# Weights of unrotated dimensions as a scale on turned queries, and rotation in place

## Chip, cores and metric

The kernel runs on the 8 cores of one Trainium2 chip, all with the same program. The metric is the device time of the slowest core in microseconds (us). Engines: PE (TensorE), DVE (VectorE), ACT (ScalarE), POOL (GpSimd), SP (SyncE, which issues the DMAs here).

## What is computed

One layer on x of 4 x 1024 x 256: attention times a gate, added to x.

```python
xn = layernorm(x)
q  = rope(rmsnorm(xn @ Wq + bq, qn_w))            # 16 heads of D = 128
lk = rope(rmsnorm(xn @ Wlk + blk, kn_w)); lv = xn @ Wlv + blv
ck = rope(rmsnorm(entries @ Wk + bk, kn_w)); cv = entries @ Wv + bv   # one entry per 4 tokens
sparse = softmax over the 8 best of q @ ck.T / sqrt(D), times cv
local  = softmax over the last 128 keys and the own one, q @ lk.T / sqrt(D), times lv
out = x + (((sparse + local) / 2) @ Wo + bo) * silu(fwht(silu(xn @ W1.T) * (xn @ W3.T)) @ W2.T)
```

`rmsnorm(x, w)` is x / rms(x) * w over the 128 dimensions of a head. `rope` rotates the first 64 of them (ROT = 64, in two halves of 32) by an angle of the token's position, and leaves the other 64 as they are. The norm weights of queries (`qn_w`) and keys (`kn_w`) are vectors of 128.

## The kernel before

Each batch element is shared by two cores; a core has 512 query tokens (4 tiles of 128) and 640 key tokens (5 tiles). The 16 heads go in 4 groups of 4 heads, so that a group's projection is a 128 x 512 tile. A *unit* is one such tile of keys or queries: 20 of keys and 16 of queries, 36 in all, numbered from 0 in the order of the list `CHAIN`. The main loop has a step for each head of each query tile: 64 heads, and some steps more at its end.

A unit passes these stages, with the lead in steps that `AHEAD` gives before its turn: PE projects (`project`, L1098); DVE adds the bias and writes y (`add_bias`, L813); ACT squares y (`squares`, L569) and DVE sums the squares (L818); ACT makes the norm factor (`factors`); POOL rotates (`rotate`, L444 to L450); for keys POOL multiplies by the factor (`k_scale`, L458); PE turns the four heads into PSUM (`turn_heads`, L1135); ACT writes the high half in 16 bits (`high`, L614) and DVE the low half, as the difference (`low`, L828).

`rotate` has three POOL operations. L444 multiplies all of y (128 x 512) by a table that holds weight times cosine for the first 64 dimensions of each head and the weight alone for the others, and writes another tile, `rot`. L447 multiplies the swapped halves (128 x 256) by weight times sine. L450 adds the two on the first 64 dimensions of `rot`. ACT fills the weight columns of that table (`plain_columns`, L727).

A head's attention: PE's scores; DVE's best eight (L850), masked local scores (L852), marking of the best (L860), a shift (L866, on a 128x2 tile) and for the head two before it the selection (L873), the guarded sums (L879, on a 128x2 tile) and their reciprocal (L883); ACT's exponentials (L621, L623) and its scaling of the sparse part (L630); POOL's scaling of the local part (`scale`, L469); PE's turn of the probabilities (L1166) and their product with the values (L1183).

Every engine has its own queue in program order, written out by hand; between engines and for every dependency inside one there are semaphores. In a step POOL scales the head three before (L469), then does `k_scale`, `rotate`, the low parts of the next weights (`weights_low`, L429), and in some steps a butterfly of the Hadamard transform on a 128 x 1024 tile (L494, L496). ACT does: its own scale, the exponentials, norm factors, the weights' high parts (L562), what comes out of PE's jobs of the step, then `squares`, then the copy of turned probabilities (L672). DVE does: selection and scores, then the jobs of the step (`add_bias`, `low` and others), then the sums of squares. The loops over jobs come from `timetable()`; the order in which PE takes three PSUM banks is that of its jobs.

Before the loop there are the layer norm, the logits of the entries' weights on DVE (`row_logits`, L918, whose result PE takes at L1213), the first five units, five tiles of the feed-forward part, and the entries' keys (`rotate_entries` on DVE).

Of the kernel before, what the change touches and what calls it, by code (L numbers as in the profile page):

```python
# [21 lines left out]
P = 128  # L22
# [39 lines left out]
def layout(parts):  # L62

    at, out = 0, {}
    for name, width in parts:
# [6 lines left out]
                      ("wkv", KC * 2 * D), ("bv", D), ("bo", HID), ("bvt", NH)))  # L72
# [80 lines left out]
def program(nc, x, xown, wqkv, qkb, wo, w1t, w3t, w2t, small, consts, spread, tables, masks, out):  # L153
    ctx = ExitStack()
    with ctx:
# [26 lines left out]
        tabc, tabs = sb("tabc", [P, TAB, D], F32), sb("tabs", [P, TAB, ROT], F32)  # L182
# [12 lines left out]
        YB, SB, FB, RB = 3, 2, 4, 4  # L195
# [4 lines left out]
        rot = sb("rot", [P, RB, HG, D], F32)  # L200
        rot2 = sb("rot2", [P, HG, 2, HALF], F32)
# [11 lines left out]
        also, _ = layout((("tables", (KT + ET + QT) * 3 * HALF), ("y", C), ("sq", C), ("t1", C), ("t2", ET * ROT), ("r", ET),  # L213
# [73 lines left out]
        had_step, had_done = sem("had_step"), sem("had_done")  # L287
        bv_done = sem("bv_done")
# [136 lines left out]
        def _(pool):  # L425
# [6 lines left out]
            def rotate(n):  # L432
                kind, _, j, _ = CHAIN[n]
                tab = (TAB_Q if kind == QRY else TAB_K) + j
                if n < len(UNIT):
                    pool.wait_ge(tabq_ready if kind == QRY else tabk_ready, 3)
# [12 lines left out]
                pool.wait_ge(rot_parts, 2 * n + 2)  # L449
                pool.tensor_tensor(to[:, :, 0:ROT], to[:, :, 0:ROT], rot2[:, :, :, :].rearrange("p h a d -> p h (a d)"),  # L450
                                   ALU.add).then_inc(rotated, 1)

            def k_scale(n):

                pool.wait_ge(fac_done, n + 1)
                pool.wait_ge(rotated, n + 1)
                to = rot[:, n % RB, :, :]
                pool.tensor_tensor(to, to, per_head(rk[:, n % FB, :]), ALU.mult).then_inc(k_scaled, 1)  # L458
# [57 lines left out]
            pool.memset(ones_f[:, :], 1.0).then_inc(set_done, 1)  # L516
            pool.memset(prob[:, :, :], 0.0).then_inc(set_done, 1)
# [37 lines left out]
        def _(act):  # L555
# [44 lines left out]
            def high(n):  # L600
# [13 lines left out]
                act.activation(to, bank_of(TURN, n)[:, :].rearrange("p (h d) -> p h d", h=HG), ACT.Copy).then_inc(hi_done, 1)  # L614
# [124 lines left out]
            act.wait_ge(small_in, 16)  # L739
            plain_columns(TAB_K, KT + ET, "kw", tabk_ready)  # L740
# [11 lines left out]
            plain_columns(TAB_Q, QT, "qw", tabq_ready)  # L752
# [3 lines left out]
            act.activation(bvh[:, :], par("bvt"), ACT.Copy, scale=0.5).then_inc(bv_done, 1)  # L756
            copy_entries()
# [10 lines left out]
            compressed_values()  # L768
            high(2)
# [33 lines left out]
        def _(dve):  # L803
            def add_bias(n):
# [15 lines left out]
            def low(n):  # L820
# [5 lines left out]
                else:  # L826
                    h, l = kh[:, :, j * P:j * P + P], kl[:, :, j * P:j * P + P]
                dve.tensor_tensor(l, bank_of(TURN, n)[:, :].rearrange("p (h d) -> p h d", h=HG), h,  # L828
                                  ALU.subtract).then_inc(lo_done, 1)
# [134 lines left out]
            def rotate_entries():  # L964
                dve.wait_ge(ck_sq, 1)
                dve.tensor_reduce(c_s[:, :], c_sq[:, :, :], AX.X, ALU.add).then_inc(ck_step, 1)
                dve.wait_ge(tabk_ready, 3)
                dve.tensor_tensor(c_t1[:, :, :], c_y[:, :, :], tabc[:, TAB_E:TAB_E + ET, :], ALU.mult).then_inc(ck_step, 1)
# [5 lines left out]
                dve.tensor_tensor(c_t1[:, :, 0:ROT], c_t1[:, :, 0:ROT], c_t2[:, :, :], ALU.add).then_inc(ck_step, 1)  # L974
                dve.wait_ge(ck_rstd, 1)
                dve.wait_ge(ck_step, 5)
                dve.tensor_tensor(c_t1[:, :, :], c_t1[:, :, :], per_head(c_r[:, :], ET), ALU.mult).then_inc(ck_step, 1)
# [115 lines left out]
        def _(pe):  # L1093
# [33 lines left out]
            def turn_heads(n):  # L1127
# [6 lines left out]
                for h in range(HG):  # L1134
                    ins = pe.matmul(bank_[:, h * P:h * P + P], rot[:, n % RB, h, :], ident, start=(h == 0),  # L1135
                                    stop=(h == HG - 1), is_transpose=True)
# [106 lines left out]
            def turn_compressed():  # L1243
                pe.wait_ge(ck_step, 6)
                for e in range(ET):
                    ins = pe.matmul(T[:, 0:C], c_t1[:, e, :], natural[:, e, :], start=(e == 0), stop=(e == ET - 1))
                ins.then_inc(ck_turned, 1)
# [207 lines left out]
```

## Time and profile before

| what | us |
|---|---|
| median of 3 runs | 340.17 (339.5 to 340.58) |
| the profiled execution | 340.74 |
| its span on the slowest core, core 1 | 339.0 |
| the other cores' spans | 332.6 to 338.6 |
| busy on core 1: PE, DVE, ACT, POOL | 309.3, 238.6, 229.3, 201.2 |

The span runs from the first to the last instruction of a core. Busy time is the time that an engine's instructions cover; a waiting engine isn't busy, but an instruction that has begun and is held up counts as busy. PE's matmuls and weight loads are told apart in the profile, as PE and PEld. The profile's line numbers are those of the kernel before.

### The profile page before, as it was taken

Reading aid. Unit: us, or ns where it says so; the run is one execution under the profiler, and the core shown is the slowest. Engines: PE = TensorE matmul, PEld = TensorE weight load, DVE = VectorE, ACT = ScalarE, POOL = GpSimd, SP = SyncE. Lnnn points to the kernel's source line nnn. Section 1 sums busy time; section 2 is a strip of 40 time slices with the busy share of each in tenths; the row PEclk is TensorE's granted clock in tenths of the full one; section 3 lists DMA queues with packets and bytes.
Section 4 is the critical chain, followed back from the end, with each engine's and each line's share of the span. In section 5 each row is a group of like instructions: output and inputs, shape, how many; then the busy total and the mean of one; then the engine's idle time right before and its main releaser. Section 6 shows DMA issues by size and latency. Waiting matters only on the chain.

```text
span 339.0 us, 6838 instructions; the slowest of 8 cores (332.6 to 339.0 us)
## 1 busy us (share of the span) xinstructions
PE 309.3 (91%) x2110; PEld 249.9 (74%) x2110; DVE 238.6 (70%) x880; ACT 229.3 (68%) x610; POOL 201.2 (59%) x271
## 2 busy tenths in 40 slices
PE   8398978879999999998898989899999999999874
PEld 8287864657888887786787857578877887988763
DVE  0878546688785858576889799957697668564541
ACT  1244645689697868695877678859797666774650
POOL 2228533998846664748798989874686545232130
PEclk9789998999999999999999999999999999999999
DMA  6994260213200200126000100210000000000000
GB/s 165 314 322 151 64 246 3 62 34 94 64 0 3 63 2 0 33 64 218 2 2 15 48 3 5 86 36 2 2 3 0 2 0 3 1 2 15 3 16 30
DMA packets 6563, 18.43 MB, mean 54 GB/s; under 512 B 608, under 2 KB 2784, under 8 KB 6016
## 3 DMA queue, kind: packets, MB, share of 16 engines
q1 hardware_dynamic: 6528, 18.00, 16.4%
q8 instruction: 17, 0.28, 0.4%
q14 instruction: 18, 0.15, 0.1%
HBM read 17.47 MB, written 0.52 MB: 53 GB/s over the span
## 4 chain that ended last, share of the span: by engine, by line
PE 67%; DVE 17%; ACT 7%; issue 4%; DMA 2%; POOL 1%; DVEq 0%; ACTq 0%; POOLq 0%
PE proj L1098 14%; PE context L1183 12%; PE proj L1308 8%; PE proj L1287 7%; PE score L1098 7%; PE turn L1166 5%; PE proj L1298 4%; PE proj L1135 3%; DVE den L879 3%; DMA wof<-x 2%; DVE ss L818 2%; ACT pt L672 2%; DVE nm L866 2%; DVE ctx_f L840 1%; DVE y L813 1%
## 5 line engine op out<-in xcount | busy, mean ns | idle before, releaser
L469 POOL TENSOR_SCALAR prob<-prob,rden 128x256 f32<-128x256 f32 x64 | 30.6, 478 | 78.9 <-DVE rden L883 71.2
L444 POOL TENSOR_TENSOR rot<-y,tabc 128x512 f32<-128x512 f32 x36 | 45.8, 1271 | 27.9 <-DVE y L813 23.6
L672 ACT ACTIVATE pt<-turn 128x512 f32<-128x512 f32 (+1 forms) x64 | 34.6, 541 | 36.4 <-PE turn L1166 36.4
L1183 PEld LDWEIGHTS context<-pt,cvf 128*128 128x128 f32 x192 | 29.3, 190 | 16.7 <-ACT pt L672 12.7
L1183 PE MATMUL context<-pt,cvf 128*128 128x128 f32 x192 | 33.3, 283 | 7.2 <-DVE ctx_f L840 4.4
L1183 PE MATMUL context<-pt,vf 128*128 128x128 f32 x256 | 39.0, 275 | 0.0
L623 ACT ACTIVATE prob<-sloc,nm,rq 128x256 f32<-128x256 f32 x64 | 38.4, 599 | 0.0
L850 DVE MAX8 st<-score 128x8 f32<-128x224 f32 (+3 forms) x64 | 22.1, 346 | 20.0 <-PE score L1098 20.0
L1166 PE MATMUL turn<-cs,prob 128*128 128x128 f32 x224 | 34.9, 273 | 0.0
L1183 PEld LDWEIGHTS context<-pt,vf 128*128 128x128 f32 x256 | 33.7, 192 | 0.0
L429 POOL TENSOR_TENSOR wcl<-wst,wch 128x512 f16<-128x512 f32 x24 | 27.8, 1162 | 8.8 <-ACT wch L562 8.8
L1308 PE MATMUL proj<-wof,ctx_f 128*128 128x256 f32 x128 | 30.5, 381 | 2.1 <-DVE ql L828 1.2
L1098 PE MATMUL proj<-wch,xnh 128*128 128x512 f16 x80 | 30.8, 385 | 0.6 <-DVE ql L828 0.6
L1098 PE MATMUL proj<-wcl,xnh 128*128 128x512 f16 x80 | 30.6, 383 | 0.0
L1098 PE MATMUL proj<-wch,xnl 128*128 128x512 f16 x80 | 30.6, 382 | 0.0
L621 ACT ACTIVATE score<-score,nm,rq 128x224 f32<-128x224 f32 (+3 forms) x64 | 29.9, 467 | 0.7 <-DVE nm L866 0.7
L1287 PE MATMUL proj<-xqf,stage 128*128 128x256 f32 x128 | 30.3, 381 | 0.0
L1308 PEld LDWEIGHTS proj<-wof,ctx_f 128*128 128x128 f32 x128 | 24.0, 190 | 7.5 <-DVE ql L828 1.7
L630 ACT ACTIVATE prob<-prob,rden 128x224 f32<-128x224 f32 (+3 forms) x64 | 27.9, 436 | 1.0 <-DVE rden L883 1.0
L450 POOL TENSOR_TENSOR rot<-rot 128x256 f32<-128x256 f32 x36 | 26.3, 730 | 2.8
L569 ACT ACTIVATE sq<-y 128x512 f32<-128x512 f32 x36 | 22.5, 625 | 7.8 <-DVE y L813 7.8
L1287 PEld LDWEIGHTS proj<-xqf,stage 128*128 128x128 f32 x128 | 24.1, 190 | 4.2
(154 smaller groups left out, 852.3 us busy)
## 6 DMA issues: line engine op xcount, KB each, us to landing
wst<-wqkv SPq DMA_DIRECT2D x12, 512.0 KB, 3.8
qkb_in<-qkb SPq DMA_DIRECT2D x8, 256.0 KB, 3.2
wof<-wo SPq DMA_DIRECT2D x1, 2048.0 KB, 8.2
stage<-w1t SPq DMA_DIRECT2D x1, 1024.0 KB, 15.4
stage<-w3t SPq DMA_DIRECT2D x1, 1024.0 KB, 17.2
stage<-w2t SPq DMA_DIRECT2D x1, 1024.0 KB, 6.1
wof<-x SPq DMA_DIRECT2D x1, 640.0 KB, 7.4
w2f<-tables SPq DMA_DIRECT2D x1, 528.0 KB, 13.4
```

What stands on the lines that cost most here:

```text
L429: pool.tensor_tensor(wcl[:, g % 2, a, k, :], wst[:, a, k, :], wch[:, g % 2, a, k, :], ALU.subtract).then_inc(w_lo[a], 1)
L444: pool.tensor_tensor(to, of, over_heads(tabc[:, tab, :]), ALU.mult).then_inc(rot_parts, 1)
L469: pool.tensor_scalar(prob[:, h, C:W], prob[:, h, C:W], rden[:, h, 1:2], 1.0, ALU.mult, ALU.mult).then_inc(p_ready, 1)
L621: act.activation(SC[m % 3][:, 0:ns], SC[m % 3][:, 0:ns], EXP, bias=nm[:, i, 0:1], scale=rq[:, q % QB, h:h + 1])
L623: act.activation(prob[:, h, C:W], sloc[:, i, :], EXP, bias=nm[:, i, 1:2], scale=rq[:, q % QB, h:h + 1], accum_out=den[:, i, 1:2]).then_inc ...
L630: act.activation(prob[:, h, 0:ns], prob[:, h, 0:ns], ACT.Copy, scale=rden[:, h, 0:1]).then_inc(psc_ready, 1)
L672: act.activation(pt[:, i, 0:cols], T[:, 0:cols], ACT.Copy).then_inc(pt_ready, 1)
L1098: ins = pe.matmul(out_, l, r, start=start and n == 0, stop=stop and n == 2)
L1166: ins = pe.matmul(T[:, n * P:n * P + P], prob[:, h, b * P:b * P + P], ident, start=(n == 0), stop=(n == len(blocks) - 1), is_transpose=True)
L1183: ins = pe.matmul(X[:, h * P:h * P + P], v, pt[:, i, cols], start=(n == 0), stop=(n == len(jobs) - 1))
L1287: ins = pe.matmul(bank_[:, i * HW:i * HW + HW], w[:, k, hcol], xqf[:, k, rows], start=(k == 0), stop=(k == KC - 1))
L1308: ins = pe.matmul(bank_[:, 0:HID], ctx_f[:, q % 2, h, :], wof[:, q // QT * HG + h, :], start=(h == 0), stop=(h == HG - 1))
```

## The change

The weights of the 64 unrotated dimensions no longer act on y. In a score both sides have them as a factor, so their product `qn_w * kn_w` acts on the queries alone, after these have been turned and each dimension lies on its own partition: `plain_w` is a column of 128 values, 1 for the rotated dimensions and that product for the others. Local keys and the entries' keys have no such weight any more. `rotate` multiplies only the first 64 dimensions, into a small tile `rot1`, and its add writes back into y; `rot` is gone. So the add has to wait for the squares, and a tile of y is overwritten only when PE has turned it; there are 6 such tiles instead of 3.

```diff
-        tabc, tabs = sb("tabc", [P, TAB, D], F32), sb("tabs", [P, TAB, ROT], F32)
+        tabc, tabs = sb("tabc", [P, TAB, ROT], F32), sb("tabs", [P, TAB, ROT], F32)
+        plain_w = sb("plain_w", [P, 1], F32)
-        YB, SB, FB, RB = 3, 2, 4, 4
+        YB, SB, FB = 6, 2, 4
-        rot = sb("rot", [P, RB, HG, D], F32)
-        rot2 = sb("rot2", [P, HG, 2, HALF], F32)
+        rot1, rot2 = sb("rot1", [P, HG, ROT], F32), sb("rot2", [P, HG, 2, HALF], F32)
...
                 pool.wait_ge(biased, n + 1)
-                if n >= RB:
-
-                    pool.wait_ge(proj_done, PLACE[TURN, n - RB] + 1)
-                of, to = y[:, n % YB, :, :], rot[:, n % RB, :, :]
+                of = y[:, n % YB, :, :]
                 if n:
                     pool.wait_ge(rotated, n)
-                pool.tensor_tensor(to, of, over_heads(tabc[:, tab, :]), ALU.mult).then_inc(rot_parts, 1)
+                pool.tensor_tensor(rot1[:, :, :], of[:, :, 0:ROT], over_heads(tabc[:, tab, :]),
+                                   ALU.mult).then_inc(rot_parts, 1)
...
                 pool.wait_ge(rot_parts, 2 * n + 2)
-                pool.tensor_tensor(to[:, :, 0:ROT], to[:, :, 0:ROT], rot2[:, :, :, :].rearrange("p h a d -> p h (a d)"),
+                pool.wait_ge(squared, n + 1)
+                pool.tensor_tensor(of[:, :, 0:ROT], rot1[:, :, :], rot2[:, :, :, :].rearrange("p h a d -> p h (a d)"),
                                    ALU.add).then_inc(rotated, 1)
...
+            pool.memset(plain_w[0:ROT, :], 1.0).then_inc(plain_one, 1)
...
+                if kind == QRY:
+                    act.activation(to, of, ACT.Copy, scale=plain_w[:, 0:1]).then_inc(hi_done, 1)
+                else:
+                    act.activation(to, of, ACT.Copy).then_inc(hi_done, 1)
...
-            def plain_columns(first, count, w, done):
-
-                act.activation(tabc[:, first:first + count, ROT:D], over_heads(par(w)[:, ROT:D], count),
-                               ACT.Copy).then_inc(done, 1)
+            def plain_weights():
+
+                rows = slice(ROT, D)
+                act.activation(plain_w[rows, :], par("qwt", rows), ACT.Copy, scale=par("kwt", rows)).then_inc(plain_done, 1)
...
                 if n >= YB:

-                    dve.wait_ge(squared, n - YB + 1)
-                    dve.wait_ge(rotated, n - YB + 1)
+                    dve.wait_ge(proj_done, PLACE[TURN, n - YB] + 1)
...
+                if kind == QRY:
+
+                    if n == UNIT[QRY, 0, 0]:
+                        dve.wait_ge(plain_one, 1)
+                        dve.wait_ge(plain_done, 1)
+                    dve.scalar_tensor_tensor(l, of, plain_w[:, 0:1], h, ALU.mult, ALU.subtract).then_inc(lo_done, 1)
+                else:
+                    dve.tensor_tensor(l, of, h, ALU.subtract).then_inc(lo_done, 1)
...
-                dve.tensor_tensor(c_t1[:, :, :], c_y[:, :, :], tabc[:, TAB_E:TAB_E + ET, :], ALU.mult).then_inc(ck_step, 1)
+                dve.tensor_tensor(c_t1[:, :, :], c_y[:, :, 0:ROT], tabc[:, TAB_E:TAB_E + ET, :],
+                                  ALU.mult).then_inc(ck_step, 1)
```

ACT's two `plain_columns` ahead of the loop are gone, and one `plain_weights` comes in behind the late constants; the two vectors that it reads are two more columns of those constants. `k_scale`, `turn_heads` and the entries' keys work in y in the same way.

## Rows read from the trace of the kernel before

**Rows 1.** The page's head: span, busy time by engine, and the chain's shares.
```profile
span 339.0 us, 6838 instructions; the slowest of 8 cores (332.6 to 339.0 us)
...
PE 309.3 (91%) x2110; PEld 249.9 (74%) x2110; DVE 238.6 (70%) x880; ACT 229.3 (68%) x610; POOL 201.2 (59%) x271
...
PE 67%; DVE 17%; ACT 7%; issue 4%; DMA 2%; POOL 1%; DVEq 0%; ACTq 0%; POOLq 0%
```

**Rows 2.** Windows: stretch, its length, busy us by engine: PE, PEld, DVE, ACT, POOL.
```profile
100.00:140.00 40.00, 39.97 (x281) 33.04 (x280) 29.70 (x126) 32.44 (x90) 24.75 (x37) 1.00 0.05 14
140.00:220.00 80.00, 74.51 (x535) 57.71 (x532) 68.42 (x242) 61.26 (x166) 66.42 (x81) 1.00 0.15 49
```

**Rows 3.** One line's instructions, each: ns at least, median, most; first and last start.
```profile
L444 POOL TENSOR_TENSOR rot<-y,tabc x36: 1261/1271/1282, 25.7 to 283.3; 128x512 f32<-128x512 f32 x36
...
L879 DVE TENSOR_SCALAR den<-den x64: 156/168/2330, 67.9 to 325.7; 128x2 f32<-128x2 f32 x64
...
L866 DVE TENSOR_SCALAR nm<-st,nrq x64: 201/210/2153, 58.5 to 323.0; 128x2 f32<-128x2 f32 x64
```

**Rows 4.** Timeline, 203 to 205 us: start us, us, engine, line, what [idle before].
```profile
203.44 0.72 POOL L447 TENSOR_TENSOR rot<-y,tabs 128x256 f32<-128x256 f32 x1
203.53 0.67 DVE L879 TENSOR_SCALAR den<-den 128x2 f32<-128x2 f32 x1
204.55 0.51 DVE L866 TENSOR_SCALAR nm<-st,nrq 128x2 f32<-128x2 f32 x1
```

**Rows 5.** Timeline, 25.5 to 31 us.
```profile
25.66 1.27 POOL L444 TENSOR_TENSOR rot<-y,tabc 128x512 f32<-128x512 f32 x1 [5.43 <-DVE y L813]
26.03 1.18 DVE L918 CUSTOM_DVE_ANT_0 wof<-wof,sml 128x256 f32<-128x256 f32 x1
...
27.75 0.41 DVE L918 CUSTOM_DVE_ANT_0 wof<-wof,sml 128x256 f32<-128x256 f32 x1
...
28.91 1.26 POOL L444 TENSOR_TENSOR rot<-y,tabc 128x512 f32<-128x512 f32 x1 [0.17 <-POOL rot L450]
...
28.96 1.50 DVE L918 CUSTOM_DVE_ANT_0 wof<-wof,sml 128x256 f32<-128x256 f32 x1
...
30.52 0.65 PE L1213 MATMUL context<-wof,cs 128*32 128x8 f32 x8 [1.00 <-DVE wof L918]
```

**Rows 6.** Chain that ended last, 54 to 60 us: start us, us, what.
```profile
55.72 1.27 POOL rot L444
...
59.81 0.30 PE proj L1135
```

**Rows 7.** Timeline, 67 to 70 us.
```profile
67.51 1.27 POOL L444 TENSOR_TENSOR rot<-y,tabc 128x512 f32<-128x512 f32 x1 [0.17 <-POOL rot L450]
67.89 0.91 DVE L879 TENSOR_SCALAR den<-den 128x2 f32<-128x2 f32 x1
...
68.98 0.63 ACT L569 ACTIVATE sq<-y 128x512 f32<-128x512 f32 x1
...
69.56 0.72 POOL L450 TENSOR_TENSOR rot<-rot 128x256 f32<-128x256 f32 x1
```

**Rows 8.** Waits of PE: who waited for whom, us in total, times, longest.
```profile
PE proj L1098 <- DVE ql L828: 0.6, 1, 0.6
```

**Rows 9.** Timeline, 285 to 291 us.
```profile
285.37 0.73 POOL L450 TENSOR_TENSOR rot<-rot 128x256 f32<-128x256 f32 x1
...
289.87 0.61 ACT L569 ACTIVATE sq<-y 128x512 f32<-128x512 f32 x1
```

**Rows 10.** Timeline, 190 to 195 us.
```profile
190.75 0.48 POOL L469 TENSOR_SCALAR prob<-prob,rden 128x256 f32<-128x256 f32 x1
...
194.72 0.49 PE L1166 MATMUL turn<-cs,prob 128*128 128x128 f32 x3
```

**Rows 11.** Groups by shape: line, engine, what xcount | busy us, mean ns | idle before.
```profile
L645 ACT ACTIVATE f_th<-f_th,ones_f 128x256 f32<-128x256 f32 x16 | 8.2, 511 | 0.5
...
L647 ACT ACTIVATE f_th<-f_th 128x256 f32<-128x256 f32 x16 | 6.7, 418 | 0.5
```

More of the change, by code:

```diff
@@ L212, in program @@
         early_wof = wof[:, :, :].rearrange("p h d -> p (h d)")
-        also, _ = layout((("tables", (KT + ET + QT) * 3 * HALF), ("y", C), ("sq", C), ("t1", C), ("t2", ET * ROT), ("r", ET),
+        also, _ = layout((("tables", (KT + ET + QT) * 3 * HALF), ("y", C), ("sq", C), ("t1", ET * ROT), ("t2", ET * ROT), ("r", ET),
                           ("s", ET)))
@@ L287, in program @@
         had_step, had_done = sem("had_step"), sem("had_done")
+        plain_one, plain_done = sem("plain_one"), sem("plain_done")
         bv_done = sem("bv_done")
@@ L435, in rotate @@
                 if n < len(UNIT):
-                    pool.wait_ge(tabq_ready if kind == QRY else tabk_ready, 3)
+                    pool.wait_ge(tabq_ready if kind == QRY else tabk_ready, 2)
                 pool.wait_ge(biased, n + 1)
-                if n >= RB:
-                    pool.wait_ge(proj_done, PLACE[TURN, n - RB] + 1)
-                of, to = y[:, n % YB, :, :], rot[:, n % RB, :, :]
+                of = y[:, n % YB, :, :]
                 if n:
                     pool.wait_ge(rotated, n)
-                pool.tensor_tensor(to, of, over_heads(tabc[:, tab, :]), ALU.mult).then_inc(rot_parts, 1)
+                pool.tensor_tensor(rot1[:, :, :], of[:, :, 0:ROT], over_heads(tabc[:, tab, :]),
+                                   ALU.mult).then_inc(rot_parts, 1)
                 halves = of[:, :, 0:ROT].rearrange("p h (a d) -> p h a d", a=2)
@@ L456, in k_scale @@
                 pool.wait_ge(rotated, n + 1)
-                to = rot[:, n % RB, :, :]
+                to = y[:, n % YB, :, :]
                 pool.tensor_tensor(to, to, per_head(rk[:, n % FB, :]), ALU.mult).then_inc(k_scaled, 1)
@@ L613, in high @@
                     to = kh[:, :, j * P:j * P + P]
-                act.activation(to, bank_of(TURN, n)[:, :].rearrange("p (h d) -> p h d", h=HG), ACT.Copy).then_inc(hi_done, 1)
+                of = bank_of(TURN, n)[:, :].rearrange("p (h d) -> p h d", h=HG)
+                if kind == QRY:
+                    act.activation(to, of, ACT.Copy, scale=plain_w[:, 0:1]).then_inc(hi_done, 1)
+                else:
+                    act.activation(to, of, ACT.Copy).then_inc(hi_done, 1)
             def exps(m):
@@ L756, in _ @@
             act.activation(bvh[:, :], par("bvt"), ACT.Copy, scale=0.5).then_inc(bv_done, 1)
+            plain_weights()
             copy_entries()
@@ L768, in _ @@
             compressed_values()
+            act.wait_ge(plain_one, 1)
+            act.wait_ge(plain_done, 1)
             high(2)
@@ L973, in rotate_entries @@
                 dve.wait_ge(ck_step, 4)
-                dve.tensor_tensor(c_t1[:, :, 0:ROT], c_t1[:, :, 0:ROT], c_t2[:, :, :], ALU.add).then_inc(ck_step, 1)
+                dve.tensor_tensor(c_y[:, :, 0:ROT], c_t1[:, :, :], c_t2[:, :, :], ALU.add).then_inc(ck_step, 1)
                 dve.wait_ge(ck_rstd, 1)
                 dve.wait_ge(ck_step, 5)
-                dve.tensor_tensor(c_t1[:, :, :], c_t1[:, :, :], per_head(c_r[:, :], ET), ALU.mult).then_inc(ck_step, 1)
+                dve.tensor_tensor(c_y[:, :, :], c_y[:, :, :], per_head(c_r[:, :], ET), ALU.mult).then_inc(ck_step, 1)
             def compressed_low():
@@ L1245, in turn_compressed @@
                 for e in range(ET):
-                    ins = pe.matmul(T[:, 0:C], c_t1[:, e, :], natural[:, e, :], start=(e == 0), stop=(e == ET - 1))
+                    ins = pe.matmul(T[:, 0:C], c_y[:, e, :], natural[:, e, :], start=(e == 0), stop=(e == ET - 1))
                 ins.then_inc(ck_turned, 1)
@@ L1425 @@
               "wcmp": rep(a("Wcmp")), "bcmp": rep(a("bcmp")), "bk": rep(a("bk")), "wkv": wkv, "bv": rep(a("bv")),
-              "bo": rep(a("bo")), "bvt": a("blv").reshape(NH, P).T}
+              "bo": rep(a("bo")), "bvt": a("blv").reshape(NH, P).T,
+              "qwt": a("qn_w").reshape(D, 1), "kwt": a("kn_w").reshape(D, 1)}
     shared = {
```

12 lines of the change are left out of this document (4 added, 8 removed).

## The prediction

> **What bounds the kernel now.** I read the head of the page first. The profiled execution took 340.74 us, of which 339.0 us is the span of the slowest core; PE is busy 91% of it, and the chain that ended last runs 67% over PE, 17% over DVE, 7% over ACT and 1% over POOL [rows 1]. So taking work off POOL is worth nothing by itself. It counts where POOL's work stands in the chain, or where it holds up an engine that does. Next the stretches [rows 2]: from 100 to 140 us PE has no idle time at all (39.97 of 40.00 us), so nothing done there can help, but neither can that stretch swallow a gain made before it. From 140 to 220 us PE is idle for 5.5 of 80 us while DVE and POOL are at 68.4 and 66.4: here DVE sets the pace. Then the single lines [rows 3]. The first multiply of a rotation, L444, always takes 1.27 us. DVE's two small operations on a 128x2 tile behave otherwise: L879 takes 0.168 us at the median and 2.33 at most, L866 0.21 and 2.15. The timeline says why: the long ones begin while a POOL instruction is running and end when it ends. At 203.53 L879 takes 0.67 us beside POOL's L447 (203.44 to 204.16) [rows 4]. The same goes for DVE's L918, which reads two tiles in SBUF: it takes 0.41 us alone and 1.18 and 1.50 us beside L444 [rows 5]. So POOL's rotation, nearly absent from the chain by name, stands in it as lengthened DVE instructions.
>
> **The change, part by part.** *Rotation on POOL.* Of its three operations the first halves, from 128x512 to 128x256. What it will read is as strided as what L447 reads, so I price it by L447: 0.73 instead of 1.27 us, 0.54 less in each of 36 units [rows 3, 4]. Bounds: nothing (if the stride alone made the time) and 0.64 (an exact half). In all POOL loses 19.4 us, and I count only what of it reaches the chain, in order of time.
>
> (a) Row logits, 26 to 31 us. L918 at 26.03 waits for the first L444 (25.66 to 26.93), the last one, at 28.96, for the second L444 (28.91 to 30.17), and PE stands idle for 1.00 us until it is done [rows 5]. With 0.73 us, the first L444 ends at 26.39, L918 and all behind it on both engines comes 0.54 earlier, the second L444 begins near 28.37 and ends at 29.10, and the last L918 ends some 0.3 us after that, near 29.4 instead of 30.46. That is 1.06, but PE is ready only 1.00 us earlier. I take 0.95; bounds 0.54 (only one of the two helps) and 1.00.
>
> (b) The first key tile of the loop. The chain passes y, L444 at 55.72 for 1.27 us, L447, L450 and the scaling, and PE waits for it until 59.81 [rows 6]. This saves 0.54 in full: the new wait for the squares is over here, as ACT squares a tile in 0.6 us right after y in this part, while POOL needs 1.46 us for its two multiplies. Bounds 0 and 0.54. The entries' own multiply on DVE also loses half its columns; under 0.2 us, left out.
>
> (c) 67.89: L879 takes 0.91 us beside L444 of unit 6, 0.74 over its median [rows 3, 7]. In the new kernel both multiplies of that unit are over by 67.4, as the queue before them is over 1 us shorter, and the add waits for the squares, which end at 69.61 [rows 7]. PE waits 0.6 us for the DVE copy behind it [rows 8], so 0.60; bounds 0 and 0.74.
>
> (d) 200 to 221 us, DVE in the chain throughout. Unit 24 costs L879 0.67-0.17 = 0.50 and L866 0.51-0.21 = 0.30 [rows 3, 4]; units 25 and 26 repeat the pattern at 212 and 219 us with 0.68 and 0.64. The three make 2.1 us. The stall by L447 goes, because L447 ends 0.54 earlier. Not all is kept: the add comes later and meets something else on DVE, and what is queued behind it on POOL (the scale L469, the key scaling, the weights' low parts, the butterflies) moves up to 1 us later and meets other DVE operations as it did before. I keep half, 1.05; bounds 0 and 2.1.
>
> *The new wait.* POOL's add writes into y, so it waits until ACT has squared it. Before, the add began at 69.56 while squares ran 68.98 to 69.61; in the last unit it began at 285.37 and the squares at 289.87 [rows 7, 9]. In 29 of the 36 units (6 to 35, counted from 0, but for 22) the squares end after the add could begin, by 0.5 to 5.7 us. So POOL stands still there, with the next heads' scale L469 behind it. Who waits for that? PE's turn of the probabilities, and it comes 3.5 us after L469's end even at the tightest place (L469 at 190.75+0.48, turn at 194.72) [rows 10], where unit 22, the one before it on POOL, doesn't wait at all, and 5 to 11 us after it elsewhere. Also ACT's scaling of the other half of the same probabilities stands behind the same squares in its own queue. Price on PE: none; if that cover were gone, up to 5.7 us a unit. While POOL waits it holds nothing that DVE needs.
>
> (e) *Weights as a pointer scale.* The 16 query copies on ACT and the 16 subtractions on DVE get a per-partition operand. ACT's logarithm with such a bias takes 511 ns, the exponential of the same tile without one 418 [rows 11]: 0.09 us dearer. On DVE I find 0.04 (L866, which has such an operand, 0.21; L879, which hasn't, 0.17 [rows 3]). Only the subtractions in the chain count, some four (69, 156, 205 and 220 us); with ACT's share about 0.1 us each, so 0.4 lost. Bounds 0 and 16 x 0.13 = 2.1. The Trainium skill (ScalarE: Activation LUTs, What ACT_TABLE_LOAD costs) puts a pointer operand at about 93 ns, so 1.5 us of ACT in all; by that rule, with every one in the chain and nothing for DVE, the sum would be 1.1 us worse. The pair of rows gives the same 93 ns.
>
> *At nothing:* two copies of table columns leave ACT before 36 us, where PE sets the pace; one small memset, one 64-row copy and two columns of a late load come in. Six y buffers for three: the tile that is overwritten was turned over 20 us earlier in every unit.
>
> Sum: 0.95+0.54+0.60+1.05-0.40 = 2.74 us. Against the profiled execution's own 340.74 that is 338.0; it stood 0.57 above the median of the runs, 340.17, so I forecast 337.4. In the likeliest case the ends are 335.8 (all terms at their best bounds: 4.4) and 339.0 (a at its lower bound, c nothing, d by a quarter: 1.2).
>
> **The rivals.**
> *More than that.* POOL idles where it used to hold DVE: all of d and c are kept, and one of the long hits that made the maxima of L879 and L866, by the butterflies, falls beside them. For it: these two take 0.4 us of some 4 us a step, so most of the time POOL's work meets neither. Against it: the butterflies' places are chance, and can as well be met once more. 0.95+0.54+0.74+2.1-0.4 = 3.9, and 0.7 of a butterfly's 2.1: 4.6, so 335.5.
> *Nothing comes of it.* Head gains stand, c and d come to nothing, and e is paid fully on ACT: 0.95+0.54-1.49 = 0: 340.2. To this case I add that the halved multiply costs as much as the whole one. Against it: the 100 to 140 us stretch hands on every head gain, and L447 shows the price.
> *Slower: the postponed add.* The place is 140 to 220 us, where 11 units are rotated and DVE sets the pace. The add used to follow its multiplies at once; now it begins at a time that ACT sets, and whatever small DVE operation it meets waits up to its 0.73 us. If it meets one in 8 of 11 units, that is 5.8 us new for 2.1 old; less a, b and c, plus e: +2.0: 342.2. It decides from about 5 full meetings of 11. For it: POOL and DVE are both over 80% busy there. Against it: a step of some 4 us has only two such moments, so an add of 0.73 us meets one in about a third of the cases and for half its length. The Trainium skill (SBUF: State Buffer, two separate sides) says of the port pair that the two share that whoever comes first holds it for the whole instruction; by that rule a late add costs DVE at most its own 0.73 us, and the trace agrees in that L447, as long, never cost L879 more than that by itself.
>
> **How the numbers follow.** Forecast 0.56, more 0.19, nothing 0.14, slower 0.11. A change under 0.3%, 1.0 us, can't be told from none here. The forecast's case lies almost wholly beyond that: faster 0.75, same 0.14, slower 0.11. The range reaches from the larger gain's time to the no-change case's: 335.4 to 340.1.
>
> **What would show it.** a: the last L918 under 1.0 us, and no idle PE before L1213. b: PE's wait before the turn at 59.8 us shorter by 0.5. c, d: L879's busy time falls by over 5 us, and its long ones no longer stand beside L447. The wait: POOL idle before the add, in most units, and PE's turns still not waiting for L469. e: query copies at 0.67 against key copies at 0.58 us. It would be wrong if L879 and L866 lose little, or if new long ones beside the add appear between 140 and 220 us.

## The result, and the profile after

The changed kernel takes 334.77 us, the median of 9 runs (334.05 to 337.42), against 340.34 us for 10 runs of the kernel before: a ratio of 0.985, with a 95% interval of 0.9826 to 0.9874. It is faster, as forecast, but by 5.6 us where 2.7 were forecast, and 334.77 lies below the low end of the range, 335.4. The prediction had the sign and most of the places right, and the size wrong. Some runs of either kernel are disturbed, with the cores of a die at a lower granted clock and the time several per cent longer, and such runs count in no ratio or interval here. The profiled execution took 335.28 us, with a span of 333.5.

The head of the page after, to be held against [rows 1]:

```profile
span 333.5 us, 6811 instructions; the slowest of 8 cores (329.3 to 333.5 us)
...
PE 307.5 (92%) x2110; PEld 248.9 (75%) x2110; DVE 238.8 (72%) x880; ACT 229.9 (69%) x609; POOL 181.0 (54%) x272
...
PE 73%; DVE 12%; ACT 8%; issue 4%; DMA 2%; POOL 0%; DVEq 0%; ACTq 0%; POOLq 0%
```

POOL lost 20.2 us of busy time, DVE lost none (238.6 to 238.8), and yet it is DVE's share of the chain that fell, from 17% to 12%. DVE does as much as before, but less of it where something waits for it. The windows over the stretch in which DVE set the pace [rows 2] say the same (columns as there: PE, PEld, DVE, ACT, POOL, then the granted clock):

```profile
140.00:220.00 80.00, 75.30 (x544) 58.96 (x543) 67.96 (x239) 62.10 (x166) 59.98 (x81) 1.00 0.16 52
```

PE does 0.8 us more work in the same 80 us.

The lines themselves after, by source (ns at least, median, most), against [rows 3]. L890 is what L879 was, L877 what L866 was, and L442 what L444 was:

```profile
L442 POOL TENSOR_TENSOR rot<-y,tabc x36: 719/728/742, 25.5 to 277.8; 128x256 f32<-128x256 f32 x36
...
L890 DVE TENSOR_SCALAR den<-den x64: 158/217/1899, 64.9 to 320.3; 128x2 f32<-128x2 f32 x64
...
L877 DVE TENSOR_SCALAR nm<-st,nrq x64: 200/209/2158, 56.5 to 317.5; 128x2 f32<-128x2 f32 x64
```

The multiply takes 0.73 us in all 36 units, as priced. The two small DVE operations did not get away. By form, with busy us and mean ns of one behind the bar (before, L879 stood at 25.8 us and 403 ns, L866 at 22.0 and 344):

```profile
L877 DVE TENSOR_SCALAR nm<-st,nrq 128x2 f32<-128x2 f32 x64 | 24.9, 389 | 0.0
L890 DVE TENSOR_SCALAR den<-den 128x2 f32<-128x2 f32 x64 | 22.8, 356 | 0.1
L840 DVE TENSOR_TENSOR kl<-proj,kh 128x512 f16<-128x512 f32 x20 | 13.7, 689 | 6.5 <-ACT kh L619 6.3
L838 DVE SCALAR_TENSOR_TENSOR ql<-proj,plain_w,qh 128x512 f16<-128x512 f32 x16 | 12.0, 748 | 3.3 <-ACT qh L617 3.1
L619 ACT ACTIVATE kh<-proj 128x512 f16<-128x512 f32 x20 | 11.5, 581 | 0.0
L617 ACT ACTIVATE qh<-proj,plain_w 128x512 f16<-128x512 f32 x16 | 10.7, 671 | 0.0
```

Together the two lost 0.1 us (47.8 to 47.7). Key and query copies stand one under the other here, and show the price of the pointer scale: 671 against 581 ns on ACT, 748 against 689 on DVE.

The waits after (us in total, times, longest):

```profile
POOL y L450 <- ACT sq L570: 67.9, 27, 5.9
POOL prob L469 <- DVE rden L894: 31.0, 20, 4.9
...
PE proj L1147 <- POOL y L458: 0.7, 1, 0.7
```

The new wait is the longest of the whole kernel, 67.9 us of POOL's time, and no wait of PE names L469 or what comes after it. The only one of PE for POOL in the loop is 0.7 us, at its first key tile (there was one of 1.8 us there before; a wait of 1.1 us for a constant at the very start stands in both kernels).

The timeline after, of several stretches (start us, us, engine, line, what, then the idle time before it), to be held against [rows 5] at 25 to 30 us and [rows 7] at 63 to 67 us:

```profile
25.51 0.73 POOL L442 TENSOR_TENSOR rot<-y,tabc 128x256 f32<-128x256 f32 x1 [5.21 <-DVE y L817]
25.88 0.64 DVE L929 CUSTOM_DVE_ANT_0 wof<-wof,sml 128x256 f32<-128x256 f32 x1
...
28.22 0.73 POOL L442 TENSOR_TENSOR rot<-y,tabc 128x256 f32<-128x256 f32 x1 [0.17 <-POOL y L450]
28.26 0.96 DVE L929 CUSTOM_DVE_ANT_0 wof<-wof,sml 128x256 f32<-128x256 f32 x1
...
29.30 0.65 PE L1225 MATMUL context<-wof,cs 128*32 128x8 f32 x8
...
64.46 0.73 POOL L446 TENSOR_TENSOR rot<-y,tabs 128x256 f32<-128x256 f32 x1
64.89 0.33 DVE L890 TENSOR_SCALAR den<-den 128x2 f32<-128x2 f32 x1
...
66.06 0.62 ACT L570 ACTIVATE sq<-y 128x512 f32<-128x512 f32 x1
66.83 0.73 POOL L450 TENSOR_TENSOR y<-rot 128x256 f32<-128x256 f32 x1 [1.65 <-ACT sq L570]
...
187.18 2.36 POOL L494 TENSOR_TENSOR stage<-stage 128x1024 f32<-128x1024 f32 x1
187.47 2.16 DVE L877 TENSOR_SCALAR nm<-st,nrq 128x2 f32<-128x2 f32 x1
...
215.55 1.13 PE L1284 MATMUL proj<-stage,cs 128*128 128x512 f32 x2 [0.97 <-DVE ql L838]
```

The last row-logit operation takes 0.96 us instead of 1.50, and PE's L1225 has no idle time left before it, where L1213 had 1.00. At 64.89 the maximum takes 0.33 instead of 0.91 us. The add begins 0.15 us after the squares' end (66.83 against 66.68). At 187 us a butterfly, L494, holds L877 for 2.16 us: the longest hits are beside POOL's longest instructions, as they were before. The last row is PE's idle time at 215 us, 0.97 us, which only two of the eight cores have; it comes up below.

**Where the 5.6 us came from.** I cut both traces at PE's turns (T2 is the turn of unit 2, the units counted from 0) and took the medians over the cores. PE's idle time before the row logits' turn: 1.00 to 0 us, and 0.14 in the entries' part behind it. T2 to T3: 7.41 to 6.94. T3 to T5: 14.08 to 13.46. T6 to T15, the stretch where PE never waits: 70.09 in both. T15 to T17: 18.04 to 17.36. T19 to T21: 14.17 to 13.34. T21 to T23: 16.35 to 16.57. T23 to T25: 19.79 to 18.45 at the median, 19.29 on two cores, the slowest one among them, which have the 0.97 us shown above where the others have none. From T25 to the end the two are the same within 0.05. There is one more difference, in how the cores stand to one another. Before, six of the eight cores have a stretch at the lower of PE's two clocks (granted 0.5, so 1.2 GHz instead of 2.4) between the row logits and the entries' turn, and it costs each 1.67 us (20.53 us from the one turn to the other, against 18.86). After, it begins there on one core of eight, and a second core is still in an earlier one when the logits' turn begins. From the slowest core of before (core 1) to the slowest after (core 6) the span fell by 5.5 us: logits 1.06, table 0.14, T2 to T3 0.47, T3 to T5 0.62, T15 to T25 1.8, half-clock stretches 1.2 (core 1 had one too, a little later), and about 0.2 in how the first transfers came in.

### The profile page after: what moved, and what is told of

It reads as the page before. It is cut to its first block, busy times and chain, and to the rows that moved or that the text cites. A ratio compares the mean times of both kernels' runs of the same rounds, so it can differ in the third digit from the quotient of the medians.

```text
span 333.5 us, 6811 instructions; the slowest of 8 cores (329.3 to 333.5 us)
## 1 busy us (share of the span) xinstructions
PE 307.5 (92%) x2110; PEld 248.9 (75%) x2110; DVE 238.8 (72%) x880; ACT 229.9 (69%) x609; POOL 181.0 (54%) x272
## 4 chain that ended last, share of the span: by engine, by line
PE 73%; DVE 12%; ACT 8%; issue 4%; DMA 2%; POOL 0%; DVEq 0%; ACTq 0%; POOLq 0%
PE proj L1110 16%; PE context L1195 13%; PE proj L1320 9%; PE score L1110 8%; PE proj L1299 7%; PE turn L1178 6%; PE proj L1310 4%; PE proj L1147 3%; DMA wof<-x 2%; ACT pt L677 2%; DVE ss L822 2%; DVE ctx_f L851 1%; PE proj L1284 1%; ACT f_th L650 1%; DVE nm L877 1%
## 5 line engine op out<-in xcount | busy, mean ns | idle before, releaser
L450 POOL TENSOR_TENSOR y<-rot 128x256 f32<-128x256 f32 x36 | 26.3, 731 | 69.2 <-ACT sq L570 67.9
L469 POOL TENSOR_SCALAR prob<-prob,rden 128x256 f32<-128x256 f32 x64 | 30.6, 479 | 31.2 <-DVE rden L894 31.0
L442 POOL TENSOR_TENSOR rot<-y,tabc 128x256 f32<-128x256 f32 x36 | 26.2, 729 | 24.0 <-DVE y L817 14.7
```

The source lines that it names most:

```text
L450: pool.tensor_tensor(of[:, :, 0:ROT], rot1[:, :, :], rot2[:, :, :, :].rearrange("p h a d -> p h (a d)"), ALU.add).then_inc(rotated, 1)
L469: pool.tensor_scalar(prob[:, h, C:W], prob[:, h, C:W], rden[:, h, 1:2], 1.0, ALU.mult, ALU.mult).then_inc(p_ready, 1)
```

## The experiments

The theories behind the first runs: A, the halved multiply holds DVE less, and that is the gain; B, the new wait moves POOL's later work, butterflies and weights' low parts among it, away from DVE's small operations between 140 and 220 us, and that is the gain of the loop; C, PE's idle time of 1.0 us before the row logits brings on the half clock, so that the gain at the head is more than that 1.0.

**The wait alone**, in the kernel before:

```
                 pool.wait_ge(rot_parts, 2 * n + 2)
+                pool.wait_ge(squared, n + 1)
```

> The kernel before with one wait more: POOL's add of the rotation waits for ACT's squares of the same unit, everything else as before, the multiply full length. Theory A (the gain inside the loop comes from the shorter multiply): nothing beyond noise between the turns of units 9 and 27, 340.3 us, or slower, as POOL only loses time. Theory B (it comes from the wait, which moves the add and the weights' low parts behind it away from DVE's two small operations): the loop gains 1.5 to 2.6 us, 338.0 to 338.8. Under both the first 31 us stay as before, with 1.0 us of idle PE ahead of the logits' turn.

337.07 us, a ratio of 0.9903 (0.989 to 0.9916), less than either theory said. T3 to the end took 275.62 us, against 279.06 before and 275.86 in the changed kernel; the head kept its idle 1.0 us. All 3.4 us of it lie between T15 and T25, more than the changed kernel's 2.6 there; T3 to T5 stayed at 14.08. So a wait by itself, with nothing made shorter, brings the whole gain of the loop.

**The short multiply alone** (in the kernel before; the unrotated half isn't written):

```
-                pool.tensor_tensor(to, of, over_heads(tabc[:, tab, :]), ALU.mult).then_inc(rot_parts, 1)
+                pool.tensor_tensor(to[:, :, 0:ROT], of[:, :, 0:ROT], over_heads(tabc[:, tab, 0:ROT]), ALU.mult).then_inc(rot_parts, 1)
...
+            pool.memset(rot[:, :, :, :], 0.0)
```

> The kernel before with the short multiply alone: only the 64 rotated dimensions of each head are multiplied, without any new wait. The weights of the other 64 dimensions and those dimensions themselves (left at zero in the tile that is turned) are left out. Theory A: head and loop gain both, 335 to 336 us. Theory B: the head gains 0.97 + 0.47 + 0.62 = 2.1 us as in the changed kernel, the loop within 0.5 us of before: about 338, less what a rarer half clock of PE in the head brings (up to 1 us).

334.68 us, 0.9834 (0.9821 to 0.9848), and T3 to the end took 275.93. So it, too, brings about the loop's gain by itself, though not at the same places: 0.8 of its 3.1 us are from T3 to T5, 2.4 between T15 and T25. The two don't add: each alone gives 3.1 to 3.4 us, both together 3.2, or 3.7 without the pointer scale, which only the changed kernel pays. One place where that is seen is PE's idle time before eight matmuls of the output projection near 155 us. The three rows are from the timelines of the kernel before, of the wait alone and of the short multiply alone, in this order (the idle time before stands in brackets; the changed kernel has 0.53):

```profile
156.91 1.99 PE L1308 MATMUL proj<-wof,ctx_f 128*128 128x256 f32 x8 [1.21 <-DVE ql L828]
```
```profile
156.20 1.99 PE L1309 MATMUL proj<-wof,ctx_f 128*128 128x256 f32 x8 [0.48 <-DVE ql L829]
```
```profile
153.10 1.99 PE L1309 MATMUL proj<-wof,ctx_f 128*128 128x256 f32 x8 [0.66 <-DVE ql L829]
```

Neither A nor B holds as stated. What both edits have in common is that they put POOL's instructions elsewhere in time.

**The short multiply in units 0 and 1 only**:

```
-                pool.tensor_tensor(to, of, over_heads(tabc[:, tab, :]), ALU.mult).then_inc(rot_parts, 1)
+                if n < 2:
+                    pool.tensor_tensor(to[:, :, 0:ROT], of[:, :, 0:ROT], over_heads(tabc[:, tab, 0:ROT]), ALU.mult).then_inc(rot_parts, 1)
+                else:
+                    pool.tensor_tensor(to, of, over_heads(tabc[:, tab, :]), ALU.mult).then_inc(rot_parts, 1)
...
+            pool.memset(rot[:, :, :, :], 0.0)
```

> The kernel before with the short multiply in units 0 and 1 only (of these two key tiles the unrotated dimensions are left out). The idle PE ahead of the logits' turn goes, 0.97 us. If the half clock of PE after it (on 6 of 8 cores between 33 and 42 us before, on 1 of 8 after) hangs on that idle time, the median time falls by 1.5 to 2.5 us (337.8 to 338.8) and few cores show that half clock; if it was chance, by 1.0 us (339.3) and most cores show it.

338.4 us, 0.9951 (0.9934 to 0.9968), 1.9 us less than before. T3 to the end is that of before (279.08), the idle time before the logits is gone, and one core of eight has the half-clock stretch behind it. The head is worth 1.9 us, and 1.0 of that is idle time.

**Without the pointer scale** (in the changed kernel; the query's unrotated dimensions stay unscaled):

```
-                    act.activation(to, of, ACT.Copy, scale=plain_w[:, 0:1]).then_inc(hi_done, 1)
+                    act.activation(to, of, ACT.Copy).then_inc(hi_done, 1)
-                    dve.scalar_tensor_tensor(l, of, plain_w[:, 0:1], h, ALU.mult, ALU.subtract).then_inc(lo_done, 1)
+                    dve.tensor_tensor(l, of, h, ALU.subtract).then_inc(lo_done, 1)
```

> The changed kernel with the query copies and subtractions without their per-partition scale (the weights of the unrotated dimensions are left out). The forecast priced the scale at 0.4 us, bounds 0 and 2.1. From the traces only the first scores, 0.06 us, wait for it: 334.7 us, as the changed kernel, against 334.4 by the forecast's price. The query copy should fall from 0.67 to 0.58 us and the subtraction from 0.75 to 0.69.

334.17 us, 0.9822 (0.9809 to 0.9835). T3 to the end took 275.39, 0.47 less than with the pointers, and T2 to T3 0.07 less. Copies go from 0.67 to 0.58 us, subtractions from 0.75 to 0.69. The pointer costs 0.5 us of the kernel, much less than its 16 x 0.15 = 2.4 us of engine time, and more than the 0.06 I had come down to after seeing the trace.

**L879 out of POOL's reach.** L879 took the larger of two numbers and a floor. A reduction over pairs, with the floor written into one of the two beforehand, does the same; the factor 2 goes into two scales that are applied anyway:

```
-                dve.tensor_scalar(den[:, i, :], den[:, i, :], DEN_MIN, 2.0, ALU.max, ALU.mult).then_inc(den_done, 1)
+                dve.tensor_reduce(dmax[:, i, :], den[:, i, :, :], AX.X, ALU.max).then_inc(den_done, 1)
...
+            pool.memset(den[:, :, :, :], DEN_MIN)
...
-                pool.tensor_scalar(prob[:, h, C:W], prob[:, h, C:W], rden[:, h, 1:2], 1.0,
+                pool.tensor_scalar(prob[:, h, C:W], prob[:, h, C:W], rden[:, h, 1:2], 0.5,
...
-                               ACT.Copy).then_inc(cv_done, 1)
+                               ACT.Copy, scale=0.5).then_inc(cv_done, 1)
```

On the kernel before, and on the changed one:

> The kernel before with L879 done another way: instead of a tensor-scalar maximum with a constant times 2 on the 128x2 tile, a maximum reduction over pairs whose second element is that constant (the factor 2 goes into the scalings behind it). If POOL blocks only DVE's operations that take a second path into SBUF (L879, L866, L918) and not its reductions (L818 always takes 0.67 us), the new L879 stays under 0.25 us in all 64 and the time between the turns of units 15 and 27 falls by 2 to 4 us: 336 to 338 us. If whatever small operation DVE has there waits for POOL, it is as long as before at times and the time stays 340.3.

> The changed kernel with the same other L879. Of the 22 us that L879 and L866 are held up there, L879's part goes. If the change gained in the loop only by removing such stalls, the two edits overlap: 333 to 334 us, the gain over the changed kernel (0.8 to 1.8) smaller than that over the kernel before. If the change gained by something else, both add up: 331 to 332.

On the kernel before: ratio 0.9845, but with a wide interval (0.9701 to 0.9989), as only two of its six runs count; its profiled run took 335.32 us, with 274.97 from T3 to the end: 4.1 less. On the changed kernel: 333.01 us, 0.9759 (0.9704 to 0.9813), 274.09 from T3 to the end, 1.8 less. The lines by source, first of the reduction in the kernel before, then of the next operation, which is as it was:

```profile
L881 DVE TENSOR_REDUCE dmax<-den x64: 145/151/156, 66.5 to 320.3; 128x2 f32<-128x4 f32 x64
...
L868 DVE TENSOR_SCALAR nm<-st,nrq x64: 202/208/1956, 57.6 to 317.5; 128x2 f32<-128x2 f32 x64
```

Of 64 reductions none takes longer than 156 ns, beside the same POOL work; the untouched line still goes up to 1.96 us. So the edit is worth 4.1 us in the kernel before and 1.8 in the changed one. In the changed kernel all of it lies in one piece, T21 to T23 (16.57 to 14.86), the one in which the change had lost 0.2. So the change had itself taken away over half of what this edit is worth. That this worth is all due to the hits, and none of it to the placement of what comes behind an earlier L879, these two runs can't tell.

**The butterflies one step later**, on the kernel before and on the changed one:

```
-BUTTERFLY_STEPS = (25, 27, 29, 31, 33, 35)
+BUTTERFLY_STEPS = (26, 28, 30, 32, 34, 36)
```

> The kernel before with POOL's six butterflies one step later each (26, 28, ... 36 instead of 25, 27, ... 35), everything else as before. In the kernel before they hold up L879 and L866 for 7.5 us between the turns of units 15 and 27. If the loop's gain in the changed kernel and in the two halves of the change is mostly a matter of where POOL's long operations fall against those two, this move alone shifts the time between those turns by 1 us or more, either way, and the 36 multiplies have nothing to do with it: 338 to 342 us, but not 340.3 within 0.5. If it is POOL's amount of work that counts, nothing changes.

> The changed kernel with the six butterflies one step later. Same question: by placement, between 333 and 337 us and not the changed kernel's 334.7 within 0.5; by amount of work, 334.7.

On the kernel before: 340.58 us, 0.9981 (0.9951 to 1.0011), so no difference, where the expectation by placement was a shift of 1 us or more. Yet that is a sum of T21 to T23 shorter by 1.6 us, and T19 to T21 longer by 0.4 and T23 to T25 by 1.2. On the changed kernel: 338.87 us, 0.9932 (0.9899 to 0.9964), 4.1 us slower than the changed kernel. T19 to T21 rose by 2.1, T21 to T23 fell by 2.1, T23 to T25 rose by 3.9. In that last piece PE waits 2.11 us for a query tile's low part, and its clock then falls; around T21 it waits 1.15 us for POOL's key scaling, for which it didn't wait there before. From this kernel's waits, its timeline, and its windows (PE, PEld, DVE, ACT, POOL, granted clock, DMA share, GB/s):

```profile
PE proj L1147 <- POOL y L458: 1.9, 2, 1.1
```
```profile
217.62 1.32 PE L1284 MATMUL proj<-stage,cs 128*128 128x512 f32 x2 [2.11 <-DVE ql L838]
```
```profile
218.00:222.00 4.00, 4.00 (x10) 2.79 (x9) 0.17 (x1) 1.11 (x2) 1.75 (x2) 0.57 0.04 13
```

Seven of eight cores have that stretch. All eight have the 2.11 us of idle time, and on the one without the stretch T23 to T25 takes 20.63 us instead of 22.31. So of some 3.9 us in the loop 1.7 are the half clock, and 2.2 the waits themselves. Where POOL's long instructions fall is worth 4 us in the changed kernel, more than the loop's whole gain, and not quite half of it comes by way of PE's clock.

**The idle time put back** (the changed kernel with the multiply over 512 columns in units 0 and 1, for which `rot1` is as wide as y; the other units are as they were), beside the changed kernel on the same chip:

```
+                if n < 2:
+                    pool.tensor_tensor(rot1[:, :, :], of, over_heads(tabc[:, tab:tab + 2, :].rearrange("p t d -> p (t d)")),
+                                       ALU.mult).then_inc(rot_parts, 1)
+                else:
...
```

> The changed kernel with the long multiply (128x512, 1.27 us) back in units 0 and 1 alone, its extra columns unused. If idle PE ahead of the logits' turn (1.0 us before, none after) is what brings the half clock of PE some 5 us later, this brings back both: 1.0 us idle, the half clock on 4 to 6 of 8 cores between 33 and 42 us, and 2 to 2.5 us on the slowest core: 336.5 to 337.3. If the half clock is chance, 1.0 us: 335.7, and the half clock there on 0 to 2 cores.

> The changed kernel once more, as the measure for the other three on this chip: 334 to 335.3 us, a ratio to the kernel before of 0.982 to 0.987.

336.23 us, 0.9864 (0.9841 to 0.9886), against 334.47, 0.9815 (0.9793 to 0.9837): 1.8 us for putting back 1.0 us of idle time. The timeline of the first, at 27 to 29 us:

```profile
27.40 1.26 POOL L443 TENSOR_TENSOR rot<-y,tabc 128x512 f32<-128x512 f32 x1 [0.17 <-POOL y L454]
27.45 1.50 DVE L933 CUSTOM_DVE_ANT_0 wof<-wof,sml 128x256 f32<-128x256 f32 x1
```

and the windows from 30 to 42 us, first of this kernel's slowest core, then of the changed kernel's (the granted clock is the number after the five engines, 0.86 and 1.00):

```profile
30.00:42.00 12.00, 11.90 (x71) 10.08 (x70) 5.67 (x15) 7.67 (x20) 5.97 (x7) 0.86 0.18 55
```
```profile
30.00:42.00 12.00, 11.91 (x79) 10.33 (x78) 6.12 (x16) 7.96 (x20) 6.67 (x9) 1.00 0.18 55
```

PE is busy for the same 11.9 us and gets through 71 matmul records instead of 79. Five cores of eight have the half clock with the idle time (one more has it later) and none without it (one has it later).

**The reduction on the changed kernel again**, on this chip, and **the reduction with the late butterflies**:

> The changed kernel with L879 as a reduction, once more, beside it on one chip: 1.2 to 2.2 us below the changed kernel, from the loop's 274.1 against 275.9 us and a trace of luck in the head.

> The changed kernel with the butterflies one step later and L879 as a reduction. With L879 as it was, the later butterflies cost 4.1 us (338.9 against 334.7). If they cost it by holding up L879 and L866, half or more of it goes with L879 out of their reach: under 335.2 us. If the cost lies in POOL's queue itself (the Hadamard rows come late to PE), it stays: 337 us (333.0 + 4).

332.72 us, 0.9768 (0.9749 to 0.9787) for the first, 1.75 us faster than the changed kernel beside it. This version beats both kernels. For the second 335.1 us, 0.9834 (0.9812 to 0.9856): the shift of the butterflies now costs 2.4 us, and cost 4.1 without the reduction. I had expected half or more of the 4.1 to go; 1.7 went. The pieces show how. With the reduction PE waits 1.45 us instead of 2.11 for that low part, and no core has a half-clock stretch behind it: T23 to T25 takes 19.96 us. Apart from the half clock the shift of the butterflies costs 2.1 us from T3 to the end with either form (277.95 against 275.86 us on the one core without the stretch, 276.19 against 274.11 with the reduction). So holding up L890 cost 0.7 us of idle time here and, by it, the clock behind. The rest comes another way: L877, still held up for 6.6 us between T15 and T27 there, has a hit of 2.15 us beside a butterfly ahead of that wait, and PE waits 0.85 us for POOL's key scaling. The second is, in part, the rival that the expectation names, POOL's own queue.

**The clock, counted over all runs.** A half-clock stretch begins between the row logits' turn and the entries' turn or it doesn't, core by core. In the profiles of the kernels that have the idle time before the logits' turn (before, the wait alone, the reduction on before, the late butterflies on before, the idle time put back) it does on 26 of 40 cores; in the nine others on 9 of 72. By the idle time of each core: 23 of 32 with 1.0 us or more, 3 of 6 with 0.15 to 0.72 us, 9 of 74 with none. In the loop it is another matter. From T6 to T35 the 14 profiles have 88 idle stretches of PE of 0.9 to 1.6 us, among them the 1.21 us at 156.91 in the kernel before, shown above, and this one of 1.14 us, which all its cores have:

```profile
214.82 0.57 PE L1183 MATMUL context<-pt,cvf 128*128 128x128 f32 x3 [1.14 <-DVE ctx_f L840]
```

Not one has a half clock behind it. Idle time of 2.11 us has it on seven of eight cores (the late butterflies on the changed kernel), 2.04 us at nearly the same place on one of five (the late butterflies on before). So the idle time in the head brings the half clock on there, as the edits that took it away and put it back show; its length alone doesn't decide.

## Why the prediction was right in its places and wrong in its size

**(a) Row logits, 0.95: right.** PE's idle time before that turn went from 1.00 to 0, and from the first multiply to the turn the traces differ by 1.06; the last operation takes 0.96 us, as said.

**(b) First key tile, 0.54: right.** Measured 0.47, net of 0.07 for the pointer scale. The chain still passes POOL there, with a wait of 0.7 us for L458. The entries' own multiply, put at under 0.2 and left out, gave 0.14.

**(c) The maximum at 67.9 us, 0.60: right.** Measured 0.62, T3 to T5, with the pointer scale already paid in it (0.12, by the kernel without it), so 0.74, the upper bound, by itself. One step of its reason didn't hold: the second multiply, L446 at 64.46, isn't over when L890 starts at 64.89, and still costs it 0.16 us.

**(e) The pointer scale, 0.40 lost: right.** Measured 0.5, of which 0.3 behind T15. ACT's part was sized by a pair of rows at 93 ns and measures 90; DVE's, put at 40 ns by the nearest rows, measures 59 to 60. The Trainium skill (ScalarE: Activation LUTs, What ACT_TABLE_LOAD costs) has about 93 ns for a pointer operand on ACT, and the trace agrees with that (90); but the sum made from it with every copy in the chain, 1.1 us worse, was too dear: of 1.4 us on ACT and 0.9 on DVE, 0.5 reached the end.

**The new wait, priced at nothing: right.** 27 waits, 67.9 us of POOL's time, none of PE's. The cover was thinner than the prediction's 3.5 us at the tightest and 5 to 11 elsewhere: in the changed kernel PE's turn comes 2.7 us after L469's end at the tightest. The slower rival named the postponed add as the place. I added up by how much L879 and L866 exceed their medians of before (0.168 and 0.210 us), for both kernels, and put each excess down to the POOL instruction that lies beside it for longest. The add held them up for 1.25 us between T15 and T27 before, and for 0.08 us in the whole kernel after. Where it waits it starts just behind the squares' end. Why that moment so seldom falls on the two small operations I can't say from these runs.

**(d) The stalls of the loop, 1.05: this is the step that failed.** It measured 2.6 us at the median core and 1.8 on the slowest, and 0.3 more of each by itself, as these are net of the pointer scale: 2.1 to 2.9 where 1.05 was put, with 2.1 as the upper bound. The mistake has two parts. First, I read one pattern, L447 beside L879 at 203, 212 and 219 us, and let it stand for the whole stretch of the loop. By PE's idle time, with its time in the trace of before, the step's own place, 200 to 221 us, gave 1.5 us on six cores: 215, 1.14 to 0.54; 221, 0.88 to 0, but on two cores, the slowest among them, 0.97 instead, so that they gained 0.5 there. Nearly as much came at places that the step didn't price: 157, 1.21 to 0.53; 182 and 184, 0.30 to 0 and 0.65 to 0.28; less 0.15 lost at 196. In the kernel before:

```profile
221.00 1.12 PE L1272 MATMUL proj<-stage,cs 128*128 128x512 f32 x2 [0.88 <-DVE ql L828]
```

The second part is the reason given: that the hits of the multiplies go. At those three units they did for the most part (1.4 us to 0.6), and a butterfly's of 1.8 us at 208 with them; but new ones of the multiplies came elsewhere. In all they held L879 and L866 up for 3.6 us between T15 and T27 before and hold them up for 3.8 now; it is the butterflies' hits that fell there, 7.9 to 5.6, and the add's, 1.25 to nothing, while those of the key scaling and the weights' low parts rose, 2.5 to 4.3. Over the whole kernel the time these two are held up didn't change (23.8 us in both): more of it now lies where PE isn't waiting for DVE (T3 to T15: 5.0 to 7.6), less where it is (15.3 to 13.8). That is why the sign "L879's busy time falls by over 5 us" did not come (25.8 to 22.8, and its neighbour rose from 22.0 to 24.9), while the time came twofold. The rival "more than that" held one of the right thoughts, that a butterfly's hit of 2.1 us may fall away, and put the time at 335.5. It got 0.19.

The experiments bear out that it is the placement: a wait alone and a shortening alone each move POOL's work and each give 3.1 to 3.4 us without adding up; moving the butterflies alone is worth nothing in one order and 4.1 us in the other, 1.7 of it by PE's clock; and taking one of the two operations out of POOL's reach brings 4.1 us in the old order and 1.8 in the new. What stays open is which of the moved instructions, in the kernel with the wait alone, no longer meets what: the two operations are held up there for as long as with the change (13.7 us between T15 and T27; over the whole kernel even longer, 27.0), 7.1 us of it by the multiplies and 2.2 by the butterflies, while the loop is 3.4 us shorter than before. So the total isn't the measure. The reading that is left is that a held-up operation counts where PE waits for it. I haven't followed that step by step, so it isn't shown.

**What no step had: the clock of PE.** The idle 1.00 us before L1213 [rows 5] was counted as 1.00 us. On six of eight cores a half-clock stretch followed it that cost 1.67 us more. The head alone gave 1.9 us, putting the idle time back cost 1.8. Since the time is that of the slowest core, and another core can take the place of one that got off, some 1 to 1.2 us of the 1.67 arrives. With the terms as measured on these two cores, a 1.06, b 0.53, c 0.74, d 2.1, less 0.48 for the pointers, and with what had no term, half clock 1.2, the entries' part 0.14 and the start 0.2, the sum is 5.5, the difference of the two spans. So the miss is this: 1.05 us by (d) on these two cores, and 1.2 by a term that the sum didn't have. The exact trigger isn't settled: with 1.0 us of idle time 9 of 32 cores kept the full clock, and 9 of 74 lost it with none.

## What to carry over

A POOL instruction made shorter or later is not priced by its own duration, but by which short DVE instructions start while it, or whatever is queued behind it, is running; where DVE sets the pace that was worth up to 4 us either way here, so take such a range from POOL's longest instructions, not from the edited ones. A tiny DVE operation that keeps being held up is best rewritten in a form that POOL can't hold: here a `tensor_reduce` in place of a `tensor_scalar` on a 128x2 tile gave 1.75 us more. And an idle stretch of PE can be worth nearly twice its length, as the clock may halve behind it: 1.0 us was, in the head, and stretches of 0.9 to 1.6 us in the loop were not. Look at the granted clock of every core, not only of the slowest.

## What the runs showed of the hardware

- `tensor_scalar` on 128x2 fp32 in SBUF took 0.16 us free and up to 2.33 beside POOL; `tensor_reduce` on 128x4 took 0.144 to 0.157 us, 64 of 64 times. The Trainium skill has two halves of a reason: in SBUF: State Buffer, two separate sides, that a DVE operation is shut out by a POOL one only in a mode that uses both ports or with two SBUF inputs, and in VectorE: DVE Perf Modes, The perf-mode tier table, that `tensor_reduce` has only its one plain form, where `tensor_scalar` has all of them. The runs agree in that the `tensor_reduce` was never held up; in which mode the `tensor_scalar` ran, none of them shows.
- The scalar by pointer costs DVE 59 to 60 ns where `scalar_tensor_tensor` (748 ns) replaces `tensor_tensor` (686 to 689) on a 128x512 tile read from PSUM, and ACT 90 ns.
- PE's granted clock halved for a stretch behind 1.0 us of idle time among the small matmuls of the head on 23 of 32 cores, behind none of 88 idle stretches of 0.9 to 1.6 us in the loop, and behind 2.11 us there on seven of eight cores and 2.04 us on one of five.
- A wait of up to 5.9 us on POOL, 27 times over, cost PE nothing in the changed kernel: PE's turn comes 2.7 us after the end of POOL's scaling or later.
